# Reordering the convolution stage: tap planes, two engines for the softmax, a third product bank

## The edit

Weights: ScalarE copies all seven taps once into contiguous planes (`s_tap`, three instructions), which `combine` and the transposes then read; the combined taps go round in a ring of their own (`s_ring`), and two single mixes are joined to one instruction of two planes. Products: three banks in turn instead of two, so that product k waits for the evacuation of k - 3. Transforms: the first step of the first head is made in two halves of rows, and the steps of the next heads are spread over other products. Softmax: in the first two heads (eight units of twelve) ScalarE takes the maximum off in its exponential, eight instructions a unit with a bias each, where VectorE had subtracted it; in all units one of the two normalised writes goes to ScalarE as four instructions. GpSimd makes some constants ahead of the group norm's square root instead of behind it. The diff, cut:

```diff
-XF_READY = (3, 2, 5, 6, 9, 10, 12)
+XF_READY = (6, 5, 8, 9, 12, 13, 15)
 XF_FREE = (2, 4, 6, 7)
-COMB_READY = {HALF: 5, TWO: 10, MTWO: 12, ONE: 17, MONE: 19}
+COMB_READY = {HALF: 4, TWO: 8, MTWO: 10, ONE: 14, MONE: 16}
+EXP_HEADS = 2
...
 
 def order():
 
-    out = [("single", ZERO), ("w", ZERO)] + [("raw", 0, n) for n in range(4)] + [("comb", HALF), ("xf", 0, 0), ("qk", 0, 0)]
-    out += [("w", HALF), ("qk", 0, 1)]
-    early = {(0, 0): [("comb", TWO), ("xf", 0, 1)], (0, 1): [("comb", MTWO)], (0, 2): [("comb", ONE)],
-             (0, 3): [("comb", MONE)], (0, 5): [("xf", 1, 0)], (0, 6): [("xf", 1, 1)],
-             (1, 5): [("xf", 2, 1)]}
-    late = {(0, 1): [("xf", 0, 2)], (0, 2): [("xf", 0, 3), ("bias",), ("single", INF)], (0, 3): [("raw", 1, 0), ("raw", 1, 1)],
-            (0, 4): [("raw", 1, 2), ("raw", 1, 3)], (0, 6): [("xf", 1, 2)], (1, 0): [("xf", 1, 3)],
-            (1, 2): [("raw", 2, 0), ("raw", 2, 1)], (1, 3): [("raw", 2, 2), ("raw", 2, 3)], (1, 4): [("xf", 2, 0)],
-            (1, 6): [("xf", 2, 2)], (2, 0): [("xf", 2, 3)], (2, 4): [("strip", 0), ("strip", 1)]}
+    out = [("single",), ("comb", HALF), ("w", ZERO)] + [("raw", 0, n) for n in range(4)]
+    out += [("xf", 0, 0), ("qk", 0, 0), ("w", HALF), ("qk", 0, 1), ("comb", TWO)]
+    early = {(0, 0): [("xf", 0, 1)], (0, 1): [("xf", 0, 2)], (0, 2): [("xf", 0, 3)], (0, 5): [("xf", 1, 0)],
+             (1, 0): [("xf", 1, 1)], (1, 5): [("xf", 2, 0)], (2, 0): [("xf", 2, 1)]}
+    late = {(0, 0): [("comb", MTWO)], (0, 1): [("comb", ONE)], (0, 2): [("comb", MONE), ("bias",)],
+            (0, 3): [("raw", 1, 0), ("raw", 1, 1)], (0, 4): [("raw", 1, 2), ("raw", 1, 3)],
+            (1, 1): [("xf", 1, 2)], (1, 4): [("xf", 1, 3)], (2, 1): [("xf", 2, 2)], (2, 4): [("xf", 2, 3)],
+            (2, 5): [("strip", 0), ("strip", 1)]}
+    mid = {(1, 2): [("raw", 2, 0)], (1, 3): [("raw", 2, 2)]}
+    soft = {(1, 0): ("soft_max", 0), (1, 1): ("soft_exp", 0), (2, 0): ("soft_max", 1), (2, 1): ("soft_exp", 1),
+            (3, 0): ("soft_max", 2), (3, 1): ("soft_exp", 2), (4, 0): ("soft_exp", 3)}
+    soft2 = {(2, 0): ("probs", 0), (3, 0): ("probs", 1), (3, 1): ("soft_max", 3), (4, 0): ("probs", 2),
+             (4, 1): ("probs", 3)}
     prep = 0
     for h in range(NH):
...
             out += early.get((h, k), [])
             if h or k:
                 out.append(("evac", h - (k == 0), (k - 1) % NP))
-            if h and k < 4:
-                out.append(("soft_max", 4 * h - 4 + k))
-            if GROUPS[k] == 2:
-                out.append(("conv", h, k, 1))
+            for part in range(2):
+                if part and GROUPS[k] == 2:
+                    out += mid.get((h, k), [])
+                    out.append(("conv", h, k, 1))
+                for table in (soft, soft2):
+                    if h and (k, part) in table:
+                        what, u = table[k, part]
+                        out.append((what, 4 * h - 4 + u))
             ahead = NP * h + k + 2
             if h == 0 and k + 2 < NP:
                 out.append(("w", k + 2))
+            if ("xf", h, 3) in late.get((h, k), []) or ("xf", h, 2) in late.get((h, k), []):
+                out += late[h, k]
             if ahead < NP * NH:
                 out.append(("qk", *divmod(ahead, NP)))
-            out += late.get((h, k), [])
-            if h and k < 4:
-                out.append(("soft_exp", 4 * h - 4 + k))
-            if h and 1 <= k < 5:
-                out.append(("probs", 4 * h - 5 + k))
+            if ("xf", h, 3) not in late.get((h, k), []) and ("xf", h, 2) not in late.get((h, k), []):
+                out += late.get((h, k), [])
+            if (h, k) in mid:
+                what, hh, n = mid[h, k][0]
+                out.append((what, hh, n + 1))
             if h == 1 and k == 0:
...
-    out += [("soft_max", g), ("soft_max", g + 1), ("windows", 1), ("soft_exp", g), ("probs", g), ("windows", 2), ("windows", 3),
-            ("soft_exp", g + 1), ("probs", g + 1)]
+    out += [("windows", 1), ("windows", 2), ("soft_max", g), ("soft_max", g + 1), ("windows", 3), ("soft_exp", g),
+            ("windows", 4), ("probs", g), ("soft_exp", g + 1), ("windows", 5), ("probs", g + 1)]
...
-        conv_ps = (PS[0], PS[1])
-        raw_ps = (PS[2], PS[5])
+        conv_ps = (PS[0], PS[1], PS[5])
+        raw_ps, gn_ps = (PS[2], PS[0], PS[1]), PS[5]
         wt_ps = (PS[3], PS[4])
         pt_ps = PS[4]
...
             assert made[0] == N_CONST_QK
 
-
-            e.wait_ge(gn_var2, 1)
-            e.tensor_scalar(gdv[:, 3:4], gdv[:, 3:4], 1e-5, None, ALU.add).then_inc(geps_ok, 1)
-            e.wait_ge(geps_ok, 1)
-            e.tensor_tensor(gdv[:, 3:4], gdv[:, 3:4], mhalf[0:C, 0:1], ALU.pow).then_inc(gn_rs, 1)
-
             const(e.memset(exw[:, :, :], 0.0))
             const(e.tensor_copy(identb[:, :], ident[:, :]))
             const(e.memset(mask[:, :], float(LD) ** -0.5))
             blocks(mask, LD)
             const(e.memset(bfr[0:C, :], 0.0))
             assert made[0] == N_CONST
+
+            e.wait_ge(gn_var2, 1)
+            e.tensor_scalar(gdv[:, 3:4], gdv[:, 3:4], 1e-5, None, ALU.add).then_inc(geps_ok, 1)
+            e.wait_ge(geps_ok, 1)
+            e.tensor_tensor(gdv[:, 3:4], gdv[:, 3:4], mhalf[0:C, 0:1], ALU.pow).then_inc(gn_rs, 1)
+
+            e.wait_ge(tap_ok, 3)
+            e.memset(s_ring.rearrange("p k (y c) -> p k y c", c=KH)[:, :, 0:WIN + 2:WIN + 1, :], 0.0).then_inc(ring_ok, 1)
 
             def strip_part(t):
...
-                if g >= 2:
-                    e.wait_ge(raw_ok, g - 1)
+                if g >= 3:
+                    e.wait_ge(raw_ok, g if h else 1)
...
-                    if k >= 2:
-                        if k - 2 in KACT:
-                            e.wait_ge(ev_act, len(KACT) * h + KACT.index(k - 2) + 1)
-                        else:
-                            e.wait_ge(ev_free, len(KDVE) * h + KDVE.index(k - 2) + 1)
-                    elif h:
-                        e.wait_ge(ev_free, len(KDVE) * (h - 1) + KDVE.index(k + NP - 2) + 1)
+                    if gg >= 3:
+                        conv_released(e, gg - 3)
                 for y in range(YT):
...
-
-                if k == ZERO:
-                    e.wait_ge(w_dm_in, 16)
-                    copy(combined(ZERO, 0), tap(0))
-                    copy(combined(ZERO, 1), tap(4)).then_inc(one_ok, 1)
-                else:
-                    e.wait_ge(wt_pe, weight(INF, 0) - WSLOTS + 1)
-                    copy(combined(INF, 0), tap(3)).then_inc(one_ok, 1)
+            def single():
+
+                src = s_raw.rearrange("p (c y x) -> p x y c", y=WIN, x=WIN)
+                dst = s_tap.rearrange("p x (y c) -> p x y c", c=KH)[:, :, 1:WIN + 1, :]
+                e.wait_ge(w_dm_in, 16)
+                copy(dst[:, 0:5:4], src[:, 0:5:4]).then_inc(tap_ok, 1)
+                copy(dst[:, 1:4], src[:, 1:4]).then_inc(tap_ok, 1)
+                copy(dst[:, 5:7], src[:, 5:7]).then_inc(tap_ok, 1)
 
             def weights_high(k):
...
-                    e.wait_ge(xf_ok, XF_OPS * h)
+                    e.wait_ge(xf_ok, XF_OPS * (h - 1) + XF_READY[ONE] - 1)
                 r0, r1 = RAW[n]
                 src = bass.AP(raw_bank(g), 0, [[512, 128], [1, 6], [WP, r1 - r0], [T, TILES]])
...
-                e.wait_ge(sub_ok, g + 1)
-                e.activation(ex[:, g % 2, :, :], ex[:, g % 2, :, :], ACT.Exp).then_inc(ex_ok, 1)
+                if g < 4 * EXP_HEADS:
+                    e.wait_ge(mx_ok, g + 1)
+                    e.wait_ge(exw_ok, max(g - 1, 0))
+                    e.wait_ge(exw1_ok, max(g - 1, 0))
+                    for n in range(8):
+                        last = e.activation(ex[:, g % 2, n, :], lt_bank(g)[0:HB, n * NO:(n + 1) * NO], ACT.Exp,
+                                            bias=mx[:, g % 2, n:n + 1])
+                else:
+                    e.wait_ge(sub_ok, g - 4 * EXP_HEADS + 1)
+                    last = e.activation(ex[:, g % 2, :, :], ex[:, g % 2, :, :], ACT.Exp)
+                last.then_inc(ex_ok, 1)
+
+            def soft_exp(g):
+                e.wait_ge(rs_ok, g + 1)
+                if g == 0:
+                    e.wait_ge(const_ok, N_CONST)
+                e.wait_ge(pt_ok, max(2 * g - 2, 0))
+                dst = diagonal(g % 2, 1)
+                for px in range(T):
+                    last = e.activation(dst[:, px], ex[:, g % 2, 2 * px, :].rearrange("p (i j) -> p i j", j=WIN),
+                                        ACT.Copy, scale=rs[:, g % 2, 2 * px:2 * px + 1])
+                last.then_inc(exw1_ok, 1)
 
...
-                if weight(k, 1) >= WSLOTS:
-                    e.wait_ge(wt_pe, weight(k, 1) - WSLOTS + 1)
+                first, by = {HALF: (0.25, 0.5), TWO: (4.0, 2.0), MTWO: (4.0, -2.0), ONE: (1.0, 1.0),
+                             MONE: (1.0, -1.0)}[k]
+                if k in (HALF, TWO, ONE):
+                    e.wait_ge(tap_ok, 3)
```

(116 more changed lines are left out.)

19 lines of the change are left out of this document (10 added, 9 removed).

## The program it belongs to

```python
qkv = einsum('oc,bchw->bohw', w_qkv, _gn(x)) + b_qkv            # group norm, then 1x1 projection
qk = concatenate([q * scale, k], axis=1)                        # per head: 64 channels, 56x56
attn = conv_general_dilated(qk, w_dm, padding=3) + b_dm         # w_dm: 49 x 64 x 7 x 7
attn = softmax(attn + bias_table, axis=2)                       # over the 49 outputs
out = sum(windows_7x7(v) * attn, axis=3)                        # 49 shifted values a pixel
x = x + (w_proj @ out + b_proj)
# then layer 1: linear attention over tokens and a quantised MLP (not touched)
```

## Where the time went without the edit

| | |
|---|---|
| time, median of 3 runs | 323.38 us (322.4 to 324.33) |
| the profiled execution: time | 322.5 us |
| its span, slowest of 8 cores | 320.8 us (319.2 to 320.8) |
| busy: TensorE matmuls, VectorE, ScalarE, GpSimd | 246.4 (77%), 221.4 (69%), 123.0 (38%), 57.8 (18%) us |
| chain that ended last | TensorE 56%, VectorE 22%, unreleased 8%, GpSimd 5%, ScalarE 4%, DMA 3% |
| first product starts, last one ends | 29.88 us, 175.55 us |
| TensorE matmuls busy in 20:30, 50:60, 80:90, 130:140 us | 4.95, 6.05, 3.54, 4.59 of 10 us |
| granted TensorE clock in 50:60, 90:100, 100:110 us | 0.54, 0.75, 1.00 |
| VectorE, ScalarE busy in 0:160 us | 118.36, 45.06 us |
| one exponential of ScalarE (98x392) | 531 ns mean |

### One profiled run, no edit

The page is one execution under the profiler, slowest core; times in us unless marked ns, Lnnn a source line. Parts: engine busy times, 40 slices in busy tenths (PEclk is TensorE's granted clock), DMA queues, the critical chain, the costliest instruction groups (busy, mean ns, idle before and its releaser), DMA issues.

```text
span 320.8 us, 5018 instructions; the slowest of 8 cores (319.2 to 320.8 us)
## 1 busy us (share of the span) xinstructions
PE 246.4 (77%) x1870; PEld 182.4 (57%) x1870; DVE 221.4 (69%) x543; ACT 123.0 (38%) x246; POOL 57.8 (18%) x77
## 2 busy tenths in 40 slices
PE   0293993999479999579999259989999946596662
PEld 0233882867268668368887249758888724342420
DVE  3798967468977579976694656648777651579852
ACT  1242220334052442012330236437666511068882
POOL 7330000000000000000006702005222331134442
PEclk9996996699959999959999755589999985759755
DMA  6600000000000000000000000000000000000102
GB/s 166 140 0 0 2 0 1 2 0 0 0 2 1 0 2 0 1 0 2 0 2 0 0 0 3 2 0 4 2 2 2 5 0 0 0 0 22 46 21 64
DMA packets 3328, 3.98 MB, mean 12 GB/s; under 512 B 2198, under 2 KB 3063, under 8 KB 3255
## 3 DMA queue, kind: packets, MB, share of 16 engines
q1 hardware_dynamic: 3304, 3.66, 4.5%
HBM read 2.45 MB, written 1.20 MB: 11 GB/s over the span
## 4 chain that ended last, share of the span: by engine, by line
PE 56%; DVE 22%; issue 8%; POOL 5%; ACT 4%; DMA 3%; SPq 1%; POOLq 0%; DVEq 0%
PE bank L566 24%; PE bank L638 6%; PE bank L667 6%; PE bank L656 5%; PE bank L545 3%; DMA ah<-in_L_conv_w_dm 3%; PE bank L619 3%; POOL trs L487 3%; DVE pl L967 3%; PE bank L530 2%; DVE q L1134 2%; DVE gx L967 2%; PE bank L606 2%; DVE tst L1124 2%; DVE rx L967 1%
## 5 line engine op out<-in xcount | busy, mean ns | idle before, releaser
L566 PE MATMUL bank<-qkh,wch 128*98 128x392 f32 x156 | 62.2, 399 | 8.1 <-DVE qkl L1031 5.0
L566 PE MATMUL bank<-qkl,wch 128*98 128x392 f32 x156 | 60.5, 388 | 0.0
L566 PE MATMUL bank<-qkh,wcl 128*98 128x392 f32 x156 | 60.2, 386 | 0.0
L566 PEld LDWEIGHTS bank<-qkh,wch 128*98 128x98 f32 x156 | 28.1, 180 | 15.8 <-issue 8.7
L1108 DVE TENSOR_TENSOR vl<-bank,vh 100x388 f16<-100x388 f32 x49 | 25.1, 558 | 12.0 <-ACT vh L751 11.8
L566 PEld LDWEIGHTS bank<-qkh,wcl 128*98 128x98 f32 x156 | 28.0, 180 | 6.1
L566 PEld LDWEIGHTS bank<-qkl,wch 128*98 128x98 f32 x156 | 28.1, 180 | 5.1
L467 POOL MEMSET vh<- 100x744 f16 x1 | 0.7, 723 | 148.9 <-DVE qkl L1031 148.9
L808 ACT ACTIVATE ex<-ex 98x392 f32<-98x392 f32 x12 | 6.4, 531 | 52.7 <-DVE ex L1080 52.7
L751 ACT ACTIVATE vh<-bank 100x388 f16<-100x388 f32 x49 | 21.9, 499 | 8.7 <-PE bank L638 7.9
L638 PE MATMUL bank<-ident,strip 97*100 97x97 f32 x196 | 24.6, 279 | 0.0
(11 more groups left out here) (160 smaller groups left out, 506.3 us busy)
## 6 DMA issues: line engine op xcount, KB each, us to landing
x<-in_x SPq DMA_DIRECT2D x2, 588.0 KB, 6.3
out<-xo SPq DMA_DIRECT2D x7, 168.0 KB, 1.9
ah<-in_L_conv_w_dm SPq DMA_DIRECT2D x1, 600.2 KB
ws<-in_L_ffn_W SPq DMA_DIRECT2D x2, 144.0 KB
ws<-in_L_conv_w_qkv SPq DMA_DIRECT2D x1, 108.0 KB
wa<-in_L_attn_Wqkv SPq DMA_DIRECT2D x1, 108.0 KB
ws<-in_L_conv_w_proj SPq DMA_DIRECT2D x1, 36.0 KB
wv<-in_L_conv_w_qkv SPq DMA_DIRECT2D x1, 36.0 KB
```

The source lines that it names most:

```text
L566: last = e.matmul(conv_bank(gg), wt[:, weight(k, part), y * 2 * NO:(y + 1) * 2 * NO], rhs, start=(part == 0 and y == 0 and term == 0), sto ...
```

## Timing with the edit

About level: a run takes 0.36% more time than it did.

The changed kernel takes 325.02 us (median of 20 runs, 323.73 to 326.49) where the kernel before takes 324.21 us in the same comparison (20 runs). The ratio is 1.0036, with a 95% interval of 1.0021 to 1.0051: slower by a third of a per cent, where 311.4 us had been forecast. The profiled execution has a span of 323.5 us on its slowest core and 319.2 to 323.5 us over the eight.

The account below looks back on a forecast made before the run. TensorE was taken to limit the convolution only by stretches, with long waits, mostly for VectorE, on the chain. 323.4 - 5 (taps) - 7 (boundaries) - 1 (clock) - 1 (start) + 2 (ScalarE) = 311.4 us, range 302 to 321.

Parts of the forecast that it names:

- the price of ScalarE's small instructions: Convolution stage: splits and evacuations queue behind ScalarE's small exponentials and further instructions, though it has room; 2 us added.
- Taps: First head: combining from contiguous planes takes about 0.55 us an operation, so TensorE's 5.1 us wait goes; 5 us saved.
- Boundaries: Two head boundaries: spread transforms and the third bank save about half of 13.7 us of waits; 7 us saved.
- the four waits that the forecast counted: TensorE in the convolution: 5.1 us for combined taps, and 5.0, 4.3 and 4.4 us placed at the head boundaries.
- Start: Before the first split: ScalarE's seven tap copies eat what halved transforms and earlier constants bring; 1 us saved.
- Clock: TensorE in the convolution stage: less idling gives back about 1 us of clock.
- The rival named in the prediction: Second and third head: ScalarE's small instructions delay plane splits, about 8 us a head, giving 327 us; slower overall had 0.09.
- Behind the convolution: After the last convolution product: nearly nothing changes; no term in the sum.
- The forecast's own bound: ScalarE in a softmax unit: one exponential of 0.53 us becomes eight small instructions, at most 4 us a unit.

## Review

### Why the prediction was wrong

The forecast was 311.4 us, faster by 3.7%; the kernel got slower by 0.36%. The step that failed is the price of ScalarE's small instructions: "it has room (45 of 160 us), but its splits and evacuations queue behind them: 2 us". **With that division of work alone put back (one subtraction of VectorE and one exponential a unit, both normalised writes on VectorE) the changed kernel takes 315.96 us instead of 325.02, 2.3% less than the kernel before.** So the instructions moved to ScalarE cost about 9 us, and they are what turned a gain into no gain. A second loss, of later products that lack time for the softmax, was not in the sum at all.

Point by point (a boundary is the stretch where one head's products end and the next head's begin):

- **Taps: right.** Combining from contiguous planes took 0.62 us an operation where it had been 0.81 us and more (0.55 us forecast), and TensorE's wait for combined taps went from 5.1 to 0.2 us. The first head got 6.5 us shorter; 5 us were forecast. No run put the taps back by themselves.
- **Boundaries: a gain, but twice the size, and in part for another reason.** Seven microseconds were put on both, to come from the transform steps spread over other products and from the third bank; they gave 14.5 us (11.6 to 4.9 us and 15.7 to 7.9 us). One of the four waits that the forecast counted was not a boundary at all: the 5.0 us for a plane's split are the wait ahead of the first product, and still there (5.1 us). The other two long ones, 4.3 and 4.4 us, stood at the transposes of a unit's logits, between the two groups of a head's first product, and the change moved these out of the boundary. With the softmax's steps alone back at their old places the boundaries took 9.2 and 15.3 us, with waits of 2.6 and 3.8 us at the same transposes. With the second and third transform step alone put back to where they had been, the first boundary stayed at 4.9 us, the second took 13.2 us instead of 7.9, and the kernel 327.71 us. So the spread steps earn their place at the second boundary, and both needed the softmax's new places, which the forecast did not count here. The third bank was not put back by itself.
- **Start: no gain.** One microsecond was forecast. The first product starts at 30.0 us where it had started at 29.3 (medians of the cores); the nine kernels made from the change by putting one or two things back, none of them at the start, have 29.1 to 30.1 us, so neither a gain nor a loss is shown. On the core profiled the chain runs through the seven tap copies, which hold ScalarE for 5.99 us and for all of which the first combinations wait; the weights landed 1 us later there as well (14.37 us after 13.37 us).
- **Clock: next to nothing.** One microsecond was put on less idling. The granted clock over the whole span was 0.834 on both dies before and 0.845 and 0.839 after.
- **ScalarE: the mis-sized term, 2 us forecast, about 9 us measured.** Its room was counted by its busy share; the queueing was named, but its 2 us were not worked out from what waits there. Eight exponentials and four writes a unit go ahead of the splits and copies for which VectorE waits; VectorE's waits for ScalarE in the later heads (92:172 us) are 23.1 us, with the split of the work put back 10.1 us (90:162 us). TensorE then stands for VectorE at the transposes of the probabilities, 3.2 us in the second head and 4.05 us in the third; with the split of the work put back it stands 1.7 and 2.9 us. Each of the two stands is followed by a group of matmuls at the lower clock level, 4.0 and 3.9 us instead of 2.47 us. Of the two parts, putting back the exponentials alone gave 319.90 us (by the ratios 1.9 points) and the writes alone 321.43 us (1.3 points): both cost. Eight exponentials also take longer, 1.6 us, than a subtraction of 0.57 us and an exponential of 0.53 us; no run changed their place in ScalarE's queue alone, so what the place and what the length costs is not separated. The rival named in the prediction, small instructions that delay the splits so that all gains are eaten (8 us a head), is what happened in kind, but with about 9 us in all, and as TensorE's waits for probabilities at few places, not for planes at many.
- **What the forecast left out: the softmax has less time in the new order.** The last unit's transposes come half a product behind its sum, where they had been a whole one. From the fourth to the seventh product the later heads took 26.0 and 28.7 us, before the change 18.6 and 17.6. With the softmax's steps back at the earlier places these were 19.0 and 17.5 us, but the boundaries and the products behind them grew by more, 327.32 us in all. Taking the split of the work back leaves 23.1 and 25.8 us, so some 13 us of the first gain are still lost there, about 1 us a head of it for transposes that moved there. Moving the last transposes later by half a product won 1.0 points of the ratio and moved part of the stand to the next boundary; moving the last sum ahead of an evacuation won nothing once the split of the work was back too. That the new places cost these products their time is shown; whether any order keeps the short boundaries and these products short is open, none was found here.
- **Behind the convolution: not quite nothing.** The way from the last product to the first value sum took 20.6 us instead of 18.6 (19.3 us with the split of the work put back).

With that division of work put back the kernel (315.96 us) comes near the forecast, but partly by luck: boundaries that gave 7 us more than forecast stand against 13 us in the later products that the sum did not hold.

The Trainium skill's page "ScalarE: Activation LUTs" (section "What ACT_TABLE_LOAD costs") gives an instruction with a bias for each partition about 280 ns and 0.833 ns an element, and lets neighbours overlap by about 93 ns. For 49 elements that is an estimate of 321 ns, and the trace agrees with 313 ns; for eight in a row the estimate is 1.92 us, and the trace shows 1.61 to 1.65 us, so the measurement decides.

The forecast's own bound, at most 4 us a unit for eight, was not too low: it was not the length of these instructions that was taken too small, but what their length does to those that wait behind them.

### What to carry to other kernels

Before work is moved to an engine that is idle most of the time, look up what in its queue the others wait for: here 12 small instructions a unit, put ahead of such copies on an engine that was busy 38% of the time, made VectorE wait 13 us longer and the kernel 9 us slower, and the matmuls paid again at the lower clock behind each of the two stands (4.0 and 3.9 us for a group of 2.47 us). A per-row constant that one instruction can apply by broadcasting can be dear as one instruction a row: eight exponentials with a bias each took 1.6 us, the one broadcast subtraction and the one exponential 1.1 us. And when two boundaries are cleared by spreading work into the stages between them, add up what the stages' own chains had as slack; here the boundaries gave 14.5 us, and the later products took 18.5 us more.

### What the runs showed of the hardware that was not expected

- Strided reads took longer on both engines. On VectorE a combination of two planes of 448 elements on 49 partitions took 0.81 us and more with a step of 49 elements between neighbours, 0.62 us contiguous. ScalarE's tap copies with the same step took 5.99 us for seven planes of 448 elements, 1.9 ns an element (5.99 us / 3136), where its split of a plane of 465 contiguous elements took 0.59 us, 1.3 ns an element with all fixed cost in it; the two also differ in partitions (49 and 128) and output type, so there the step is not isolated.
- VectorE's write of the first 1792 normalised elements a partition took 2.72 us in the kernel before, while GpSimd filled `exw` (14.13 to 15.98 us on the core profiled), and 1.21 us in the kernel after, where GpSimd had nothing to do then, on each of the eight cores; the second part, 1344 elements, took 0.96 and 0.97 us. No run isolates it, but the size fits GpSimd's 1.85 us: VectorE's operation, begun 0.08 us after the fill, got 1.5 us longer. The Trainium skill's page "SBUF — State Buffer" (section "SBUF: two separate sides") says that a GpSimd operation and a VectorE operation in a mode with two ports lock a shared pair of ports: whichever starts first holds it for the whole instruction, and the other blocks. The trace is in line with that, but it does not show VectorE's mode, and the 1.5 us are less than the 1.77 us of the fill that were left.
